# Unread products of weights in strips of 32 and 64 array rows, ahead of the first sums of a recommender tower

### Which function is being tuned?

```python
e = stack([tbl_f[ids[:, f]] for f in range(26)], axis=1)        # 512 x 26 x 32
x1 = einsum('bik,bjk,hij->bhk', e, e, W1) + b1[None, :, None]
x2 = einsum('bik,bjk,hij->bhk', x1, e, W2) + b2[None, :, None]
z = sum(concatenate([x1, x2], axis=1), axis=-1)                 # 512 x 256
h = maximum(concatenate([z, dense_ctx], axis=1) @ W_top1 + b_top1, 0)
h = maximum(h @ W_top2 + b_top2, 0)
y = h @ W_top3
```

### What does the change do?

A function `keep_warm` is added and called once, after the wait for the 26 evictions and before the remaining waits ahead of the blocks. It multiplies strips of the folded W1 (`w1f`) by themselves: 48 rounds of four strips of 32 rows, 27 columns wide, then 36 rounds of two strips of 64 rows, 54 columns wide; every strip loads 96 columns of weights and writes to the bank of `ring` of its own number. Nothing reads the results; `sums(0, 0)` writes the banks anew.

```diff
@@ in the program of TensorE
+            def keep_warm():
+                for rows, n in ((ROWS, 48), (2 * ROWS, 36)):
+                    width = NL * rows // ROWS
+                    for i in range(n):
+                        for q in range(P // rows):
+                            strip = slice(q * rows, (q + 1) * rows)
+                            at = i % 8 * width
+                            nc.tensor.matmul(ring[q][0:ALONE, at:at + width], w1f[strip, 0:ALONE],
+                                             w1f[strip, 0:width], start=True, stop=True)
...
             pe.wait_ge(s_F, NF)
+            keep_warm()
             pe.wait_ge(s_clear, 2)
             pe.wait_ge(s_set, 2)
             pe.wait_ge(s_ident, 1)
```

### Where does the old version spend its time?

The page is one execution under the profiler, slowest core; times in us unless marked ns, Lnnn a source line. Parts: engine busy times, 40 slices in busy tenths (PEclk is TensorE's granted clock), DMA queues, the critical chain, the costliest instruction groups (busy, mean ns, idle before and its releaser), DMA issues.

```text
span 170.9 us, 3041 instructions
## 1 busy us (share of the span) xinstructions
PE 134.6 (79%) x1068; PEld 122.8 (72%) x1068; DVE 96.8 (57%) x515; ACT 102.5 (60%) x200; POOL 105.2 (62%) x110
## 2 busy tenths in 40 slices
PE   0199990004998906999999999699999699999995
PEld 0166650004987805999899999589999699999993
DVE  5125899999799523561008799713979463226100
ACT  0877779530479897616766529676635956672023
POOL 4777787777777777777777777777777740000000
PEclk9999998555699985599999999999999969999999
DMA  2995000010000001000101100010010000000000
GB/s 22 351 377 196 18 12 12 12 19 13 15 15 12 12 16 16 12 12 13 18 12 16 15 12 12 12 19 12 15 18 12 13 12 4 0 0 4 0 0 0
DMA packets 5115, 5.80 MB, mean 34 GB/s; under 512 B 2118, under 2 KB 3914, under 8 KB 4972
## 3 DMA queue, kind: packets, MB, share of 16 engines
q0 software_dynamic: 3328, 1.71, 6.5%
q1 hardware_dynamic: 1196, 2.75, 4.9%
q10 hardware_dynamic: 576, 1.15, 1.8%
HBM read 5.60 MB, written 0.00 MB: 33 GB/s over the span
## 4 chain that ended last, share of the span: by engine, by line
PE 51%; ACT 16%; POOL 15%; DVE 7%; issue 6%; DMA 3%
PE ring L577 29%; POOL emb L236 15%; PE z_ps L594 10%; ACT diag L260 7%; PE h_ps L635 5%; PE z_ps L644 3%; ACT room_t L203 2%; PE h_ps L626 2%; DMA emb<-in_tbl,idx 2%; DVE across L196 2%; DVE room_t L203 2%; ACT w L310 2%; PE h_ps L587 2%; ACT room_t L277 2%; DVE embT L360 1%
## 5 line engine op out<-in xcount | busy, mean ns | idle before, releaser
L236 POOL DMA_INDIRECT emb<-in_tbl,idx x104 | 104.5, 1005 | 32.8 <-issue 31.4
L577 PE MATMUL ring<-diag,pairs 128*96 128x108 f32 (+1 forms) x512 | 52.7, 266 | 16.8 <-DVE diag L369 15.4
L577 PEld LDWEIGHTS ring<-diag,pairs 128*96 128x96 f32 (+1 forms) x512 | 51.3, 176 | 18.6 <-issue 16.6
L277 ACT COPY room_t<-ring 96x432 f32<-96x432 f32 (+1 forms) x64 | 32.7, 519 | 20.7 <-PE ring L577 20.7
L377 DVE TENSOR_TENSOR pairs<-embT 128x32 f32<-128x32 f32 (+12 forms) x104 | 36.9, 372 | 10.9 <-PE ring L577 10.6
L360 DVE STREAM_TRANSPOSE embT<-emb 128x32 f32<-128x32 f32 x104 | 24.4, 237 | 31.1 <-DMA emb<-in_tbl,idx 30.6
L260 ACT COPY diag<-embT 32x416 f32<-32x416 f32 (+2 forms) x48 | 31.5, 657 | 13.4 <-DVE embT L360 12.9
L594 PE MATMUL z_ps<-room_t,w 124*128 124x128 f32 (+7 forms) x256 | 31.9, 285 | 0.0
L594 PEld LDWEIGHTS z_ps<-room_t,w 124*128 124x128 f32 (+7 forms) x256 | 30.8, 200 | 0.6 <-issue 0.2
L567 PE MATMUL ring<-w1f,room_t 128*128 128x352 f32 x52 | 17.5, 502 | 7.7 <-DVE w1f L517 7.7
L567 PEld LDWEIGHTS ring<-w1f,room_t 128*128 128x128 f32 x52 | 10.8, 210 | 13.9 <-DVE w1f L517 7.7
(11 more groups left out here) (53 smaller groups left out, 95.9 us busy)
## 6 DMA issues: line engine op xcount, KB each, us to landing
emb<-in_tbl,idx POOLq DMA_INDIRECT x104, 2.4
top<-in_top SPq DMA_DIRECT2D x1, 1026.5 KB, 12.1
room_t<-in_w SPq DMA_DIRECT2D x3, 256.0 KB, 5.0
room_t<-in_w ACTq DMA_DIRECT2D x3, 256.0 KB, 6.1
wz_nat<-in_wz SPq DMA_DIRECT2D x1, 640.0 KB, 8.1
w_nat<-in_w ACTq DMA_DIRECT2D x1, 352.0 KB, 4.5
room_t<-in_w SPq DMA_DIRECT2D x1, 128.0 KB, 7.2
out_y<-y SPq DMA_DIRECT2D x4, 0.5 KB
```

The costliest lines, as they stand in the source:

```text
L236: nc.gpsimd.indirect_dma_start(emb[b % 2][:, f, :], None, tables[f], bass.IndirectOffsetOnAxis(ap=idx[:, b, f:f + 1], axis=0)).then_inc(s_ ...
L277: nc.scalar.copy(dst, src).then_inc(s_T, 1)
L577: last = nc.tensor.matmul(ring[n % RING][0:ROWS_OF[c], i * WIDE:(i + 1) * WIDE], pairs[c][:, r, :], diag[:, r, :, :], start=True, stop=True)
```

### How long did it take before?

| | us |
|---|---|
| time before, median of 3 runs (lowest, highest) | 172.33 (171.9, 172.53) |
| profiled execution: its own time | 172.77 |
| profiled execution: its span | 170.9 |
| TensorE matmul, busy | 134.6 (79%) |
| VectorE, busy | 96.8 (57%) |
| ScalarE, busy | 102.5 (60%) |
| GpSimd, gathers: busy; idle before them; of it issue | 104.5; 32.8; 31.4 |
| granted clock of TensorE, mean of 24 to 27, 27 to 31, 31 to 36, 36 to 41, 41 to 46, 46 to 51 us | 1.00, 0.71, 0.50, 0.50, 0.53, 1.00 |

### Did it help?

Change in run time: +5.3%.

| | before | after |
|---|---|---|
| time, median of 3 runs (lowest, highest), us | 172.33 (171.9, 172.53) | 181.35 (181.23, 181.65) |
| ratio, 95% interval | | 1.0531 [1.0487, 1.0576] |
| profiled execution: own time; span, us | 172.77; 170.9 | 181.65; 179.8 |
| TensorE matmul, busy, us | 134.6 | 158.1 |
| first sums begin; their 64 records take, us (chain) | 40.68; 8.59 | 50.48; 8.64 |

What follows compares the result with a forecast made beforehand. GpSimd's gathers, through VectorE's diag, were taken to bound block 3's sums at about 141.6 us, with what follows unchanged: 172.33 - 0.4 = 171.9 us, range 171.3 to 175.0.

Steps and rivals of the forecast that it cites:

- That the clock falls in the pause and costs 2.4 us in the first sums: Block 0: after TensorE's idle pause at clock 0.50, the first sums' 64 records take 8.58 us, against 6.16 in block 1.
- That the strips hold the clock: In the pause before block 0's sums: if the strips keep the clock up, block 0 gains 2.4 us.
- The price by columns: Strips in the pause: 24 ns per 27-wide record, 48 per 54-wide, 16.1 us in all, ending at 41.9 us.
- The rival that was named: Strips in the pause: weight loads make records 45 ns, strips last 23.8 us, time about 178.4 us; slower side's chance 0.35.
- 0.5 us of slack at block 3: Sums of block 3: everything before moves their start by at most 0.5 us; the slow case subtracted this.
- up to 35 ns a record: Strips in the pause: at a pace up to 35 ns a record, nothing of their length shows at the end.
- That little of an early gain reaches the end: Block 3: GpSimd's gathers and VectorE's diag keep the sums from starting before about 141.6 us, so only 0.4 us is saved.

### Why was the prediction wrong?

- **That the clock falls in the pause and costs 2.4 us in the first sums: right.** With unread products over all 128 rows, 108 columns wide, in the pause, the clock stayed at 1.00 and the first sums took 6.13 us instead of 8.58.
- **That the strips hold the clock, on which all its prices rest: the step that failed, and the main cause of the outcome.** The forecast priced every strip at the full clock. The strips kept TensorE busy without a break, and still the granted clock went from 1.00 to 0.84 in 27 to 29 us and to 0.50 after; over 27 to 31 us that is a mean of 0.67, no better than the 0.71 of the idle pause before the change. At 0.50 the 32-row records came every 40 ns instead of 21 and the 64-row ones every 80 ns instead of 43.5 (measured with that kind alone in the pause). The strips took 24.9 us. At full clock the same records would take 384 x 21 + 144 x 43.5 = 14.3 us, an estimate from these paces, and the pause had room for about 14.9 (25.8 to 40.7). The first sums began 9.80 us late, block 1 9.89 us late, and the profiled span grew by 8.9. The proof is the change with every strip 108 columns wide: the same 528 records took 16.2 us at clock 1.00, and the kernel 172.7 us beside 172.18 before. Narrowness goes with the fall, and idle rows don't: products 27 columns wide over all 128 rows lost the clock too (0.62 in 27 to 29 us, then 0.50) and ended at 48.87 us, while strips of 32 rows, 108 columns wide, held it at 1.00. Whether width alone decides, or width beside the 96 columns of weights that every product here loads, stays open.
- **The price by columns, 24 and 48 ns a record and 16.1 us for all strips: 24.9 us measured. For the full clock the total was near, by luck, as its reasoning was wrong.** Time does not go by columns here. Over all rows a record of 27 columns takes 1.88 / 22 = 85 ns at full clock, one of 108 columns 94 ns. The narrow strips came to 21 ns, a quarter of the 85, because four ran side by side, and four 108-column strips did the same, at 24 ns a record against 94 for one full-height product.
- **The rival that was named, 178.4 us at 45 ns a record: the right outcome for another reason.** The average was 24.89 / 528 = 47 ns, but by the clock, as above, and not because every strip pays for its load of weights: at full clock the narrow strips came every 21 ns with the same load. It put the end of the first sums 6.5 us later than before, and it came 9.85 us later. Of the 3.3 us between, 2.4 are the first sums, which the rival let run in 6.2 us and which took 8.6, because the clock was still at 0.50 when the strips ended; 1.1 are the strips, 24.9 us for 23.8, less 0.2 for an earlier start. The rival also took off 0.5 us of slack at block 3. That was room for an earlier start only: TensorE itself was last there before the change, so a delay has nothing to use up, and 172.33 + 6.5 = 178.8. Nor is it so that up to 35 ns a record would not show: by its own terms the first sums would end 1.2 us later than before, 0.7 us after its slack. A chance of 0.35 was given to the side that came true, and the range ended at 175.0, as if this way were excluded.
- **That little of an early gain reaches the end, because the gathers bound the sums of block 3: right in size, its mechanism mostly not borne out.** With the clock held and the first sums 2.4 us shorter, the kernel took 171.9 us beside 172.09, ratio 0.9975 [0.9927, 1.0024]. Before the change, though, the sums of block 3 followed two layers of TensorE's own, of 2.20 and 2.82 us, partly at clock 0.50, and not the gathers. Only with every strip 108 columns wide did the gathers decide (`diag` complete at 142.25 us, sums at 142.36). In the traces of the four other kernels whose products ended inside the pause, VectorE had finished its part of `diag` at 139.69 to 140.20 us, and the sums began 0.9 to 3.2 us after that, once TensorE or ScalarE's part of `diag` was done. What did shorten the gain in the trace with the clock held was the weighing in block 0: it began 2.33 us earlier, took 6.85 us instead of 5.34, as the clock was at 0.50 until about 74 us, and left 0.82 us at block 1. But it took 6.80 us as well with the 32-row strips alone, where it began only 0.49 us earlier, so this is not shown to follow from the early start. Where the gain goes over many executions stays open.
- **Harm beyond the pause: none to speak of.** With the 32-row strips alone, which end at 38.8 us, the kernel took 173.02 us beside 172.09, ratio 1.0040 [1.0001, 1.0080]. What those few tenths are was not tried.

The granted clock was 0.50 at the end of the idle pauses, of the 15.4 us before the change and of the 7.9 us behind the wide 32-row strips. It was 0.50 as well from 29 to 49 us of the kernel after and of the one with 27 columns over all rows, with TensorE busy for 2.00 us of every 2, so in these traces its busy share doesn't tell whether the clock holds. What sets the clock is not shown.

### What carries over to other kernels?

Filler for the clock has two conditions, and both are read from the trace: the granted clock must stay at 1.00 while it runs, and at the clock that it really gets it must end before the first product that somebody reads. Size it for the low clock, or leave a margin, since the overrun here was paid almost in full (9.8 us at the first sums, 8.9 at the end), while a warm start returned 2.4 us in the first sums and nothing at the end that could be measured. Before adding it, ask what waits later in the kernel for something that the filler doesn't move.

### What did the runs show of the hardware?

- Under unread products 27 columns wide, begun at a granted clock of 1.00, the clock was 0.62 to 0.84 in 27 to 29 us and 0.50 after, over 32 rows and over 128 alike, with TensorE busy all the time; 108 columns wide held 1.00 over 32 and over 128 rows, and 54 columns wide over 64 rows.
- The 64-row strips, 54 columns wide, held 1.00 for the 9 us that they ran from a full clock, but 11.8 us of them did not raise the clock from 0.50.
- At 0.50 records came about half as often as at 1.00: one every 40 ns against 21 for the narrow 32-row strips, 80 against 43.5 for the 64-row ones, 159 against 85 for 27 columns over all rows.
- Over all rows, a record of 27 columns took 85 ns at full clock and one of 108 columns 94 ns: a quarter of the columns saved a tenth of the time.
- At full clock two strips of 64 rows side by side take 43.5 ns a record, four of 32 rows 21 to 24 ns, one product over all rows 85 to 94 ns: nearly the whole gain of two and of four.
